# Rotations issued by another queue, biases moved between squares, and a last unit turned by TensorE, in an attention layer on eight cores

**Trace summary.** The page is one execution under the profiler, slowest core; times in us unless marked ns, Lnnn a source line. Parts: engine busy times, 40 slices in busy tenths (PEclk is TensorE's granted clock), DMA queues, the critical chain, the costliest instruction groups (busy, mean ns, idle before and its releaser), DMA issues.

```text
span 291.5 us, 4654 instructions; the slowest of 8 cores (284.7 to 291.5 us)
## 1 busy us (share of the span) xinstructions
PE 239.9 (82%) x1730; PEld 152.5 (52%) x1730; DVE 192.2 (66%) x293; ACT 157.5 (54%) x199; POOL 116.5 (40%) x56
## 2 busy tenths in 40 slices
PE   0899899839894999999989999998696969696071
PEld 0434455217573575665756576766282727375071
DVE  3938659827747587869597777876585857774024
ACT  1087889945309473976397368628461726161021
POOL 0510039707932990497059609912990000000000
PEclk9998898897887698898899889889597968889577
DMA  3997061897896848878987998888785756484800
GB/s 102 209 228 160 1 144 34 204 247 177 190 216 147 189 99 198 217 170 191 223 202 177 220 211 186 205 192 204 174 194 131 163 137 156 103 185 110 190 2 18
DMA packets 27863, 47.43 MB, mean 163 GB/s; under 512 B 5952, under 2 KB 9152, under 8 KB 27072
## 3 DMA queue, kind: packets, MB, share of 16 engines
q1 hardware_dynamic: 25680, 38.31, 57.5%
q10 hardware_dynamic: 2160, 8.82, 12.5%
HBM read 5.16 MB, written 0.13 MB: 18 GB/s over the span
## 4 chain that ended last, share of the span: by engine, by line
PE 48%; DVE 12%; issue 10%; ACT 9%; ACTq 6%; POOL 5%; DMA 5%; SPq 3%; DVEq 0%; POOLq 0%
PE sc_ps L386 16%; PE o_ps L400 12%; PE g_ps L353 7%; DVE prob_t L529 7%; ACTq L231 5%; PE g_ps L357 5%; ACT prob_t L699 4%; DVE prob_t L551 4%; SPq L265 3%; DMA xqT_t<-xqT 2%; DMA rot_t<-raw_t 2%; ACT toe_t L690 2%; POOL raw_t L336 2%; POOL raw_t L332 2%; POOL rot_t L333 2%
## 5 line engine op out<-in xcount | busy, mean ns | idle before, releaser
L699 ACT ACTIVATE prob_t<-prob_t,neg_max_t,neg_p_t 128x2048 f32<-128x2048 f32 x32 | 66.8, 2089 | 66.0 <-DVE neg_max_t L537 51.4
L529 DVE CUSTOM_DVE_ANT_0 prob_t<-sc_ps,toe_t 128x1024 f32<-128x1024 f32 x64 | 76.5, 1212 | 37.0 <-PE sc_ps L386 31.7
L551 DVE STREAM_TRANSPOSE prob_t<-prob_t 128x2048 f32<-128x2048 f32 x32 | 73.4, 2310 | 25.0 <-ACT prob_t L699 24.8
L386 PE MATMUL sc_ps<-raw_t 64*128 64x512 f32 x256 | 76.4, 721 | 12.0 <-DVE neg_max_h_t L529 12.0
L400 PEld LDWEIGHTS o_ps<-pM_t,v_t 128*64 128x64 f32 x1024 | 64.8, 154 | 26.8 <-issue 26.6
L400 PE MATMUL o_ps<-pM_t,v_t 128*64 128x128 f32 x1024 | 68.8, 300 | 12.1 <-DMA pM_t<-prob_t 12.1
L332 POOL TENSOR_TENSOR raw_t<-raw_t,rope_t_t 128x1152 f32<-128x1152 f32 x14 | 37.0, 2645 | 90.8 <-DMA rot_t<-raw_t 90.8
L386 PEld LDWEIGHTS sc_ps<-raw_t 64*128 64x128 f32 x256 | 26.9, 216 | 37.4 <-issue 36.2
L357 PEld LDWEIGHTS g_ps<-wv_t,xM_t 128*128 128x128 f32 x256 | 33.3, 202 | 17.2 <-issue 17.2
L336 POOL TENSOR_TENSOR raw_t<-raw_t,rot_t 128x1152 f32<-128x1152 f32 x14 | 37.0, 2639 | 1.1
L333 POOL TENSOR_TENSOR rot_t<-rot_t,rope_t_t 128x1152 f32<-128x1152 f32 x14 | 37.0, 2646 | 0.0
(11 more groups left out here) (90 smaller groups left out, 110.8 us busy)
## 6 DMA issues: line engine op xcount, KB each, us to landing
pM_t<-prob_t SPq DMA_DIRECT2D x256, 128.0 KB, 2.4
rot_t<-raw_t ACTq DMA_DIRECT2D x24, 288.0 KB, 5.8
rot_t<-raw_t SPq DMA_DIRECT2D x8, 144.0 KB, 2.5
xT_t<-xT ACTq DMA_DIRECT2D x4, 256.0 KB, 8.5
dist_t<-distances SPq DMA_DIRECT2D x1, 576.0 KB, 10.4
v_t<-wv SPq DMA_DIRECT2D x2, 256.0 KB, 10.9
dist_t<-distances SPq DMA_DIRECT2D x1, 512.0 KB, 10.9
wo_t<-wo SPq DMA_DIRECT2D x2, 256.0 KB, 11.0
```

Of the source, the lines that this page charges most:

```text
L386: mm = nc.tensor.matmul(sc_ps[:, 2 * h + c], k[rows, qt, HALF:HK], k[rows, half, W * c:W * c + W], start=True, stop=True)
L529: vec.tensor_tensor_reduce(prob[u % 2][h][:, HALF * half:HALF * half + HALF], sc_ps[:, 2 * h:2 * h + 2].rearrange("p a b -> p (a b)"), toe ...
L551: vec.transpose(prob[u % 2][h], prob[u % 2][h]).then_inc(squares, 1)
L699: sca.activation(prob[u % 2][h], prob[u % 2][h], ACT.Exp, bias=neg_max[:, u % 2, h:h + 1], scale=neg_p[:, 2 * (u // 2) + h:2 * (u // 2) + ...
```

**Old kernel.**

| what | before |
|---|---|
| time, median of 3 runs | 298.85 us (296.8, 298.85, 299.71) |
| span of the profiled execution, slowest core | 291.5 us (eight cores: 284.7 to 291.5) |
| busy PE, DVE, ACT, POOL | 239.9, 192.2, 157.5, 116.5 us |
| granted TensorE clock, mean of that core | 0.855 |
| chain of waits: PE, DVE, ACT, ACTq, POOL, DMA, SPq | 48%, 12%, 9%, 6%, 5%, 5%, 3% |
| squares turned by VectorE (L551) | x32, 2310 ns each |
| squares moved by SyncE's DMAs (L265) | x256, 2.4 us from issue to landing |
| rotations issued by ScalarE (L231) | x24, 5.8 us from issue to landing |

**Reference program.**

```python
q, k = _rope(q, c, s), _rope(k, c, s)
scores = einsum('bhqd,bhkd->bhqk', q, k) * SCALE
kb = -p * log1p(a * abs(pos[None, :] - pos[:, None]))      # p, a: one value a head
attn = softmax(scores + kb[None], axis=-1)
out = einsum('bhqk,bhkd->bhqd', attn, v).reshape(B, S, H * D) @ out_w.T
x = _layernorm(x + out)
x = _layernorm(x + einsum('bsi,oi->bso', x, sign(weight)))
```

**Patch.** Four edits. The four rotation DMAs of pairs 2 to 7 are issued by SyncE: pair 2 between the moves of units 0 and 1, pair (u + 6) / 2 behind the move of unit u + 2 for even u. From u = 9 on, VectorE runs the even step's bias and maximum between the two squares of a unit and not behind both. The last unit's squares aren't turned by VectorE nor moved by DMA: its exponential is written, in another order of keys, over two raw buffers that are free by then, TensorE transposes it in 32 blocks of 128x128 behind unit 13, and ScalarE and VectorE each copy half of the blocks from PSUM to pM. Norms, second product and output are done tile by tile, the first tile's first norm ahead of the last unit's residual, the square root's table load ahead of the last copy of an output, and two output DMAs take the place of one.

```diff
+LAST = UNITS - 1
+SPLIT_FROM = 9
...
+        mixed = [raw[b][:].rearrange("p a b -> p (a b)")[:, 0:S] for b in ((NPAIR - 2) % K_RING, (NPAIR - 3) % K_RING)]
...
+        def turned_tile(h, c):
+
+            return pM[:, LAST % 2, h, :, 4 * c:4 * c + 4, :]
+
+        def wait_for_turned(queue, h, c):
+
+            if c % 2:
+                queue.wait_ge(turned_dve, 2 * h + c // 2 + 1)
+            else:
+                queue.wait_ge(turned_act, 2 * h + c // 2 + 1)
+
         def rotate(queue, pair):
...
-                if u >= UNITS:
+                if u >= LAST:
...
             move(0)
+            rotate(sp, 2)
             move(1)
             for u in range(UNITS):
                 move(u + 2)
+                if u % 2 == 0 and (u + 6) // 2 < NPAIR:
+                    rotate(sp, (u + 6) // 2)
...
-            sp.wait_ge(y_done, QT)
-            sp.dma_start(a["out"].rearrange("(t p) d -> p t d", p=P), y_fin).then_inc(y_out, 16)
-            sp.wait_ge(y_out, 16)
+            for t in range(QT):
+                sp.wait_ge(y_done[t], 1)
+                sp.dma_start(a["out"][P * t:P * t + P, :], y_fin[:, t, :]).then_inc(y_out, 16)
+            sp.wait_ge(y_out, 16 * QT)
...
-                for part in range(2):
-                    pe.wait_ge(moved[u % 2][part], 128 * (u // 2 + 1))
+                if u < LAST:
+                    for part in range(2):
+                        pe.wait_ge(moved[u % 2][part], 128 * (u // 2 + 1))
                 for n in range(NB):
+                    if u == LAST and n % 4 == 0:
+                        for h in range(2):
+                            wait_for_turned(pe, h, n // 4)
...
+            def turn_last(h):
+
+                pe.wait_ge(exp_done, 2 * LAST + h + 1)
+                for c in range(4):
+                    if h == 0:
+                        pe.wait_ge(biased, 2 * STEPS)
+                    else:
+                        wait_for_turned(pe, 0, c)
+                    for i in range(4):
+                        n = 4 * c + i
+                        mm = nc.tensor.transpose(
+                            sc_ps[:, c, P * i:P * i + P],
+                            mixed[h][:, P * n:P * n + P], ident[:])
+                    mm.then_inc(turned, 1)
...
+                if u == LAST - 2:
+                    turn_last(0)
+                    turn_last(1)
 
             pe.wait_ge(sign_done, 1)
             for t in range(QT):
                 pe.wait_ge(x1_done, t + 1)
-                nc.tensor.transpose(g_ps[t][:, 0:P], x1[:, t, :], ident[:]).then_inc(x1_tr, 1)
-            for t in range(QT):
+                wait_for_turned(pe, 1, t)
...
-                    turn_squares(u + 2, h)
+                turn_squares(u + 2, 0)
+                if u < SPLIT_FROM:
+                    turn_squares(u + 2, 1)
                 for h in range(2):
                     bias_and_maximum(2 * u + 6, h)
-                invert(u + 2)
-                if 0 <= u < UNITS - 1:
+                if u >= SPLIT_FROM:
+                    turn_squares(u + 2, 1)
+                if u + 2 < LAST:
+                    invert(u + 2)
+                if 0 <= u < LAST - 2:
                     residual(u, 0)
                     residual(u, 1)
 
+            def take_turned(h):
+                for c in (1, 3):
+                    dve.wait_ge(turned, 4 * h + c + 1)
+                    if h == 0 and c == 1:
+                        dve.wait_ge(pv_done, LAST - 1)
+                    vec.tensor_copy(turned_tile(h, c), sc_ps[:, c].rearrange("p (n i q) -> p i n q", n=4, i=4)
+                                    ).then_inc(turned_dve, 1)
+
+            residual(LAST - 2, 0)
+            residual(LAST - 2, 1)
+            take_turned(0)
+            take_turned(1)
...
-            residual(UNITS - 1, 0)
-            residual(UNITS - 1, 1)
-
-            def norm(out_t, before, done):
-                for t in range(QT):
-                    vec.bn_stats(stats[:, t, 0:6], y[:, t, :]).then_inc(stats_done, 1)
-                for t in range(QT):
-                    dve.wait_ge(stats_done, before * QT + t + 1)
-                    vec.bn_aggr(mean_var[:, t, :], stats[:, t, 0:6]).then_inc(var_done, 1)
-                dve.wait_ge(std_done, before + 1)
-                chain(vec.reciprocal(inv_std, std), fin_step)
-                for t in range(QT):
-                    vec.tensor_scalar(out_t[:, t, :], y[:, t, :], mean_var[:, t, 0:1], inv_std[:, t:t + 1],
-                                      ALU.subtract, ALU.mult).then_inc(done, 1)
-
+            invert(LAST)
+
+            def norm(out_t, t, n, done):
+
+                k = QT * n + t
+                vec.bn_stats(stats[:, t, 0:6], y[:, t, :]).then_inc(stats_done, 1)
+                dve.wait_ge(stats_done, norms[n, t])
+                vec.bn_aggr(mean_var[:, t, :], stats[:, t, 0:6]).then_inc(var_done, 1)
+                dve.wait_ge(std_done, norms[n, t])
+                chain(vec.reciprocal(inv_std[:, k:k + 1], std[:, k:k + 1]), fin_step)
+                vec.tensor_scalar(out_t[:, t, :], y[:, t, :], mean_var[:, t, 0:1], inv_std[:, k:k + 1],
+                                  ALU.subtract, ALU.mult).then_inc(done, 1)
+
+            def add_ffn(t):
+                dve.wait_ge(x1_done, t + 1)
+                dve.wait_ge(ffn_done, t + 1)
+                vec.tensor_tensor(y[:, t, :], sc_ps[:, 2 + t, 0:DM], x1[:, t, :], ALU.add).then_inc(y2_added, 1)
+                dve.wait_ge(y2_added, t + 1)
+
+            residual(LAST - 1, 0)
+            residual(LAST - 1, 1)
+            dve.wait_ge(y_added, 2 * LAST)
+            norm(x1, 0, 0, x1_done)
+            residual(LAST, 0)
+            residual(LAST, 1)
             dve.wait_ge(y_added, 2 * UNITS)
-            norm(x1, 0, x1_done)
-            dve.wait_ge(x1_done, QT)
-            for t in range(QT):
-                dve.wait_ge(ffn_done, t + 1)
-                vec.tensor_tensor(y[:, t, :], sc_ps[:, t, 0:DM], x1[:, t, :], ALU.add).then_inc(y2_added, 1)
-            dve.wait_ge(y2_added, QT)
-            norm(y_fin, 1, y_done)
+            norm(x1, 1, 0, x1_done)
+            add_ffn(0)
+            norm(y_fin, 0, 1, y_done[0])
+            add_ffn(1)
+            norm(y_fin, 1, 1, y_done[1])
...
+                to, scores = prob[u % 2][h], prob[u % 2][h]
+                if u == LAST:
+
+                    act.wait_ge(scored, 4 * (NPAIR - 1))
+                    to = mixed[h].rearrange("p (n r k) -> p r n k", n=NB, r=4)
+                    scores = scores.rearrange("p (r n k) -> p r n k", n=NB, r=4)
+                sca.activation(to, scores, ACT.Exp, bias=neg_max[:, u % 2, h:h + 1],
...
-            rotate(act, 2)
...
+            def take_turned(h):
+                for c in (0, 2):
+                    act.wait_ge(turned, 4 * h + c + 1)
+                    if h == 0 and c == 0:
+                        act.wait_ge(pv_done, LAST - 1)
+                    sca.activation(turned_tile(h, c), sc_ps[:, c].rearrange("p (n i q) -> p i n q", n=4, i=4),
+                                   ACT.Copy).then_inc(turned_act, 1)
+
+            for u in range(LAST - 1):
                 exponential(u + 2, 0)
                 copy_output(u)
                 exponential(u + 2, 1)
@@ -744,17 +825,19 @@
                     empty(job)
                 if u % 2:
                     logarithm(u + 5)
-                elif (u + 6) // 2 < NPAIR:
-                    rotate(act, (u + 6) // 2)
-
+            take_turned(0)
+            take_turned(1)
+            copy_output(LAST - 1)
             sca.preload_act_table_set("sqrt_and_others")
-            for n in range(2):
-                act.wait_ge(var_done, QT * (n + 1))
-                sca.activation(std, mean_var[:, :, 1], ACT.Sqrt, bias=EPS).then_inc(std_done, 1)
+
+            copy_output(LAST)
+            for n, t in ((0, 0), (0, 1), (1, 0), (1, 1)):
+                k = QT * n + t
+                act.wait_ge(var_done, norms[n, t])
+                sca.activation(std[:, k:k + 1], mean_var[:, t, 1:2], ACT.Sqrt, bias=EPS).then_inc(std_done, 1)
                 if n == 0:
-                    for t in range(QT):
-                        act.wait_ge(x1_tr, t + 1)
-                        sca.activation(x1T[:, t, :], g_ps[t][:, 0:P], ACT.Copy).then_inc(x1T_out, 1)
+                    act.wait_ge(x1_tr, t + 1)
+                    sca.activation(x1T[:, t, :], sc_ps[:, t, 0:P], ACT.Copy).then_inc(x1T_out, 1)
 
 
 # ---- launch: every core gets all of x and the weights, its own queries, and the positions that follow from them
```

More of the change, by code:

```diff
@@ L148, in layer @@
         mean_var = end[:, 4 * Q + 32:4 * Q + 32 + 2 * QT].rearrange("p (t n) -> p t n", t=QT)
-        std, inv_std = end[:, 4 * Q + 48:4 * Q + 48 + QT], end[:, 4 * Q + 64:4 * Q + 64 + QT]
+        std, inv_std = end[:, 4 * Q + 48:4 * Q + 48 + 2 * QT], end[:, 4 * Q + 64:4 * Q + 64 + 2 * QT]
         fw_raw = end[:, 5 * Q:5 * Q + DM]
@@ L171, in layer @@
```

(29 more changed lines are left out.)

**Estimate beforehand.** Three stretches had their own limits: ScalarE's list holding rotations, a nearly full TensorE then waiting behind squares, and the end's moves. Gains of 4 + 2 + 3 + 7 = 16 us, less 2 to 3 for the clock, gave 285.5 us (278.5 to 292).

**After the run.** Run time went down by 7.6%.

The kernel after took 276.31 us, the median of 6 runs (273.55 to 277.0), beside 298.3 us (296.8 to 299.71) for the kernel before in 6 runs: ratio 0.924, 95% interval 0.917 to 0.931, or 22 us. The ratio is taken over those executions alone in which no group of four cores lagged at a lower clock, and so isn't exactly the quotient of the two medians (0.926). The profiled execution took 273.55 us, and its span on the slowest core is 271.7 us. Mean granted clock of the slowest core: 0.866, where it was 0.855.

The account below looks back on a forecast made before the run.

Parts of the forecast that it names:

- The clock, 2 to 3 us taken off: Whole kernel: a busier TensorE may be granted a lower clock, so 2 to 3 us come off the 16 us sum.
- The end, 7 us: Last unit: product 15 no longer waits for 16 moves, gaining 6 us; norms by tile gain 1 us more.
- The rotations, 6 us: From 83 to 200 us: rotations out of ScalarE's list gain 4 us at the first, 2 us over the rest.
- The even bias, 3 us: Late units: the even bias comes one square earlier in four units, 9 us, of which perhaps 3 us are left.
- other waits: Late units: unnamed waits that leave perhaps 3 us of the even bias's 9 us.
- The rival, SyncE's list as the limit (304 us): SyncE's list: rotations wait for GpSimd, moves behind; six pairs lose 2 us each, outweighing the end's 7; slower chance 0.04.

**Why the prediction was right on the direction and too small in size.**

The main cause of the result is the new end, that is the last unit turned by TensorE in place of 16 moves, with norms and output by tile: by itself it took 9.1 us from 289.5. Second is SyncE issuing the rotations, 7.0 us by itself and 3.6 when taken out of the whole; third the even bias moved between the squares, 3.5 us on top of the rotations. The three parts, each added to the ones before it, give 7.0, 3.5 and 8.5 us, and the whole change measured 18.9 us at that level (289.5 us before) and 22 us in the first comparison (298.3 us before).

Forecast were 13.4 us (285.5 us for 298.85), and 276.3 us lie below the range that began at 278.5. Of the 8.6 us that were missing, 2.6 are what was taken off for the clock, 2.9 are terms of the sum that were too small (18.9 us for 16), and 3.1 are the difference between the first comparison and the later one. The intervals of those two ratios overlap (0.917 to 0.931 and 0.927 to 0.942), and no run shows a cause for that last part.

- **The clock, 2 to 3 us taken off: this step failed.** The prediction said that a busier TensorE may get a lower clock, and shortened a sum of 16 us for it. Where both kernels ran beside each other again, the mean granted clock of the eight cores was 0.918 to 0.921 in the seven executions of the kernel before and 0.952 to 0.959 in the four of the kernel after: it rose. In the two first profiles that of the slowest core went from 0.855 to 0.866. There the fear did come true in one stretch: in the steady stage (100 to 190 us) it fell from 0.89 to 0.81, and of 9.7 us gained at unit 2 4.6 were left at unit 9; in the later profile of the same kernel that stage ran at 0.98. In the late units of the two first profiles it went from 0.89 to 0.85 between 210 and 235 us and from 0.80 to 0.93 between 235 and 260. The sign was wrong where TensorE had been waiting: with the even bias put back, eight scores behind a wait of 2.93 us took 3.79 us, and in the whole kernel after, behind 0.29 us, 1.99. There a removed wait gave its own length and 1.8 us of lower clock.
- **The end, 7 us: mis-sized.** The mechanism was right: 32 transposes in 3.71 us and copies in their shadow take the place of 16 moves of 10.2 us. It measured 9.1 us alone and 8.5 behind the rest. From the start of product 13 (the product of unit 13 with the values) to the end of product 15, 26.5 us passed in the kernel before and 20.0 with the new end alone, 6.5 us for the 6 forecast; from there to the span's end 9.3 to 9.9 us passed with the old norms and 8.2 to 8.5 with the norms by tile, about 1 us as forecast. The traces so show 7.6 us of the 9.1, and the rest isn't located. One step was missing from the prediction: it put product 14 right behind the transposes, but with the whole change the units before are so fast that it waits another 2.1 us for its own moves and takes 5.4 us for 3.71.
- **The rotations, 6 us: near in size alone, half right in cause.** They measured 7.0 us alone and 3.6 in company. The prediction charged the 4.04 us in which ScalarE issues four DMAs. But ScalarE had been idle for 9.84 us, and 5.8 of those were a wait for GpSimd to finish the pair before, in front of the issue. With SyncE issuing and only that wait left in ScalarE's list the kernel took 276.9 us for 270.6, while in a kernel with the rotations put back the later issues (3.89 us at 108 us) cost nothing, as the exponential waited for VectorE anyway. As the kernel with the wait alone also made the waits longer (30.7 us in four), how the gain splits into wait and issue stays open.
- **The even bias, 3 us: near, by luck in part.** It shortens units 9 to 13 by 8.8 us (59.5 to 50.7), which is the 9 us of four squares, and 3.5 us are left in the time. The prediction guessed the difference as "other waits". They have a name: the units become shorter than SyncE's list, so products 14 and 15 wait for moves and then take 5.71 and 6.60 us, where they took 4.43 and 5.43 with the rotations alone.
- **The rival, SyncE's list as the limit (304 us): right as a mechanism and far off in size.** SyncE's queue grew from 3% to 11% of the chain, and VectorE's wait for moves, 5.3 us in the kernel before, was 11.6 us in one trace of the kernel after and 3.4 in the other. The list is 32 issues of 0.63 us and 3.4 us of rotation, 23.6 us, for two units, which took 27.1 and 28.4 us on average from unit 2 to unit 9 in these traces. So it takes back a part only: of 7.0 us gained at unit 2 by moving the rotations, 3.4 were left at unit 9.

The Trainium skill (DMA: Bandwidth & Descriptors, Rules for kernel authors) says that spreading DMAs over issuing queues doesn't raise bandwidth and only saves issue time. For the first half, the traces moved 202 GB/s between 110 and 135 us with the rotations in ScalarE's queue and 205 with all in SyncE's, so the number of queues made no difference that they show; for the second the runs show one thing more that was saved, the wait ahead of the issue.

**What to carry to other kernels.**

Look in an engine's list not only for what a DMA issue takes but for the semaphore that it waits for; the idle time before the next instruction, less the issue, is the wait's share of the price, and moving the issue to a queue that can afford to wait takes both off the engine. The new queue gets them: here moves stood behind the rotations, and half of the 7.0 us gained at unit 2 was gone by unit 9. Price a TensorE wait together with the instructions behind it, at the clock at which they ran (here 3.79 us behind a wait and 1.99 without one). And when several parts of a change speed up one stage, check which list is next in line (here 16 issues of 0.63 us a unit): the third part is paid at the rate of that list, not at its own.

**What the runs showed of the hardware.**

- Eight score matmuls (64x512, float32) took 1.99, 2.39 or 3.7 to 3.8 us, and 64 products took 3.71 or 4.43 us, by the granted clock: 2.4 GHz full, a mean of 0.81 of it, and 1.2 GHz after waits. The last value of the scores stood, but for one case, behind waits of 1.10 to 5.87 us; waits of 2.00 and 2.66 us were also followed by 2.39 and 1.99, so the length of the wait alone doesn't decide it.
- In the profile of the kernel after, cores 0 to 3 ran from 100 to 190 us at a granted clock of 0.81 with TensorE busy 89.24 of 90 us, and cores 4 to 7 at 0.98 with 81.3 to 82.5 us. The Trainium skill (TensorE: Matmul & The Clock Gate, Part 1) describes a limit by current that takes a whole die to 13/16 of the clock when several of its cores run dense matmuls. The trace agrees in value and in the four cores that share it. With rotations and even bias alone it was otherwise: core 0 at 0.81 and core 1 at 0.83 with cores 2 and 3 of their die at 0.98, and the measurement decides, so that here it is not always the whole die. Why some cores have it, no run here shows.
- Four rotation DMAs issued by ScalarE took 3.8 to 5.2 us of its queue, the same four by SyncE 3.4 us, and they landed in 4.4 us (median) instead of 5.8.
- The kernel before took 298.3 us in the first comparison and 289.67 and 289.52 us on two chips later, and the same change was worth 22 us in the first and 18.9 us on the last (ratios 0.924 and 0.935). The clock differs with the time: 0.854 to 0.880 on the eight cores in its profile, and a mean over the eight cores of 0.916 to 0.924 in the later executions (0.886 in one that took 300.91 us). Why it differs, no run shows.
